# One transfer order on SyncE, and another order of VectorE's list, in a graph attention with two kernels and layernorm

## The edit

Three things change. SyncE issues the loads of `x_blocks` too, which ScalarE issued at the end of its list; each group's blocks come in two halves of two graphs with semaphores of their own, the first half after the transposed half's trip and the scale rows, the second after the stores. The loads of x for the residual move from before the trip to behind it. VectorE takes the low part of the fourth value chunk and the sum `kt_whole` earlier, and sets the three masked edges between the low parts of T's chunks 0 to 3, which stood after all three before. ScalarE's `split_k` and `exp_g` move accordingly.

```diff
-                for q in range(P // Q):
-                    sp.dma_start(x_blocks[q * Q:(q + 1) * Q],
-                                 x_group[:, :, q * P:(q + 1) * P].rearrange("b (j p) d -> p (b j) d", p=Q))\
-                        .then_inc(blocks_loaded[q], 16)
+                for q in range(P // Q):
+                    sp.dma_start(x_blocks[q * Q:(q + 1) * Q, half * GB * C // 2:(half + 1) * GB * C // 2],
+                                 x_group[2 * half:2 * half + 2, :, q * P:(q + 1) * P]
+                                 .rearrange("b (j p) d -> p (b j) d", p=Q)).then_inc(blocks_loaded[half][q], 16)
...
-            def transfers(g, parity, y_before=None, x_before=None):
-
-                if x_before is not None:
-                    for b in range(GB):
-
-                        sp.wait_ge(y_stored[b], 16 * (g - DEPTH))
-                        sp.dma_start(x_nodes[1 - parity][:, b], x_before[b]).then_inc(x_loaded[1 - parity][b], 16)
+            def transfers(g, parity, y_before=None, x_before=None, x_next=None):
+
                 if g is not LAST:
                     turn_over(g)
                     scale_to_rows(g)
...
+                if x_next is not None:
+                    sp.wait_ge(xt_turned, GB * (g + AHEAD) + 2)
+                    blocks_of(x_next, 0)
+                if x_before is not None:
+                    for b in range(GB):
+
+                        sp.wait_ge(y_stored[b], 16 * (g - DEPTH))
+                        sp.dma_start(x_nodes[1 - parity][:, b], x_before[b]).then_inc(x_loaded[1 - parity][b], 16)
...
                     coef_to_rows(g)
                 if y_before is not None:
                     store(g - DEPTH, parity, y_before)
+                if x_next is not None:
+                    sp.wait_ge(xt_turned, GB * (g + AHEAD + 1))
+                    blocks_of(x_next, 1)
...
-                exp_g(g)
+                if before:
+                    split_k(g - 1)
                 for t in range(NT):
                     split_t(g + 1, t)
-                    if t == 1 and before:
-                        split_k(g - 1)
+                    if t == 0:
+                        exp_g(g)
...
-                if x_next is not None:
-                    load_blocks(g + AHEAD + 1, x_next)
...
-                if b == 0:
+                if b % 2 == 0:
                     for q in range(P // Q):
-                        dve.wait_ge(blocks_loaded[q], 16 * (g + 1))
+                        dve.wait_ge(blocks_loaded[b // 2][q], 16 * (g + 1))
...
                 split_v(g, parity, 2)
+                if ahead:
+                    turn_x(g + AHEAD, 2)
+                if before:
+                    sum_k(g - 1)
                 add_s(g)
+                split_v(g, parity, 3)
                 add_d(g, before)
                 mask_l(g)
-                split_v(g, parity, 3)
-                if before:
-                    sum_k(g - 1)
-                edges_g(g)
-                edges_lt(g, before)
-                edges_gt(g)
                 for t in range(NT):
                     split_t(g + 1, t)
-                    if t == 1 and before:
-                        split_k(g - 1)
-                    if t == 2 and ahead:
-                        turn_x(g + AHEAD, 2)
+                    if t == 0:
+                        edges_g(g)
+                    if t == 1:
+                        edges_lt(g, before)
+                    if t == 2:
+                        edges_gt(g)
                     if t == 3:
+                        if before:
+                            split_k(g - 1)
                         coefficients(g)
                         turn_coef(g, not before)
-                    if t == 5 and ahead:
+                    if t == 4 and ahead:
                         turn_x(g + AHEAD, 3)
```

More of the change, by code:

```diff
@@ L192, in attention_layernorm @@
         x_loaded = [[sem(f"x_loaded{i}_{b}") for b in range(GB)] for i in range(2)]
-        blocks_loaded = [sem(f"blocks_loaded{q}") for q in range(P // Q)]
+        blocks_loaded = [[sem(f"blocks_loaded{half}_{q}") for q in range(P // Q)] for half in range(2)]
         y_stored = [sem(f"y_stored{b}") for b in range(GB)]
@@ L238, in _, with blocks_of @@
         def _(sp):
-            def blocks_of(x_group):
+            def blocks_of(x_group, half):
                 for q in range(P // Q):
-                    sp.dma_start(x_blocks[q * Q:(q + 1) * Q],
-                                 x_group[:, :, q * P:(q + 1) * P].rearrange("b (j p) d -> p (b j) d", p=Q))\
-                        .then_inc(blocks_loaded[q], 16)
+                    sp.dma_start(x_blocks[q * Q:(q + 1) * Q, half * GB * C // 2:(half + 1) * GB * C // 2],
+                                 x_group[2 * half:2 * half + 2, :, q * P:(q + 1) * P]
+                                 .rearrange("b (j p) d -> p (b j) d", p=Q)).then_inc(blocks_loaded[half][q], 16)
             for k in range(C):
@@ L248, in _ @@
             sp.dma_start(wg_raw[:], by_rows(w_grav)).then_inc(wg_loaded, 16)
-            blocks_of(x[0:GB])
+            for half in range(2):
+                blocks_of(x[0:GB], half)
             sp.dma_start(wo_raw[:], by_rows(w_o)).then_inc(wo_loaded, 16)
@@ L255, in _ @@
             sp.wait_ge(xt_turned, GB)
-            blocks_of(x[GB:2 * GB])
+            for half in range(2):
+                blocks_of(x[GB:2 * GB], half)
             sp.wait_ge(wot_made, C)
@@ L259, in _ @@
                 sp.dma_start(x_nodes[0][:, b], x[b]).then_inc(x_loaded[0][b], 16)
+            sp.wait_ge(xt_turned, 2 * GB)
+            for half in range(2):
+                blocks_of(x[2 * GB:3 * GB], half)
             x_pairs = x.rearrange("(i q b) n d -> i q b n d", q=2, b=GB)
@@ L296, in coef_to_rows @@
                              coef_dram.rearrange("v n -> (v n)").partition_broadcast(P)).then_inc(coef_loaded, 16)
-            def transfers(g, parity, y_before=None, x_before=None):
+            def transfers(g, parity, y_before=None, x_before=None, x_next=None):
+                if g is not LAST:
+                    turn_over(g)
+                    scale_to_rows(g)
+                if x_next is not None:
+                    sp.wait_ge(xt_turned, GB * (g + AHEAD) + 2)
+                    blocks_of(x_next, 0)
                 if x_before is not None:
@@ L304, in transfers @@
                         sp.dma_start(x_nodes[1 - parity][:, b], x_before[b]).then_inc(x_loaded[1 - parity][b], 16)
+                if g is 0:
+                    sp.wait_ge(w_lo_made, 3 * C)
+                    for b in range(GB):
+                        sp.dma_start(x_nodes[1][:, b], x[GB + b]).then_inc(x_loaded[1][b], 16)
                 if g is not LAST:
[L306 to L309, removed]
-                        for b in range(GB):
-                            sp.dma_start(x_nodes[1][:, b], x[GB + b]).then_inc(x_loaded[1][b], 16)
                     coef_to_rows(g)
@@ L320, in _ @@
                 transfers(g, g % 2, y_before=group(y, g - DEPTH) if g >= DEPTH else None,
-                          x_before=group(x, g - 1) if g > DEPTH else None)
+                          x_before=group(x, g - 1) if g > DEPTH else None, x_next=group(x, g + AHEAD + 1))
             with sp.Fori(0, ROUNDS) as i:
-                transfers(2 * i + HEAD, 0, y_before=y_pairs[i + 1, 0], x_before=x_odd[i, 0])
-                transfers(2 * i + HEAD + 1, 1, y_before=y_pairs[i + 1, 1], x_before=x_pairs[i + 2, 0])
+                transfers(2 * i + HEAD, 0, y_before=y_pairs[i + 1, 0], x_before=x_odd[i, 0], x_next=x_pairs[i + 3, 1])
+                transfers(2 * i + HEAD + 1, 1, y_before=y_pairs[i + 1, 1], x_before=x_pairs[i + 2, 0],
+                          x_next=x_pairs[i + 4, 0])
             for g in range(NG - TAIL, NG):
-                transfers(g, g % 2, y_before=group(y, g - DEPTH), x_before=group(x, g - 1))
+                transfers(g, g % 2, y_before=group(y, g - DEPTH), x_before=group(x, g - 1),
+                          x_next=group(x, g + AHEAD + 1) if g + AHEAD + 1 < NG else None)
             for b in range(GB):
@@ L564, in split_wot @@
                 hi_of(wot_hi[:, k], ring[k][:]).then_inc(wot_hi_made, 1)
-            def load_blocks(g, x_group):
-                act.wait_ge(xt_turned, GB * g)
-                for q in range(P // Q):
-                    act.dma_start(x_blocks[q * Q:(q + 1) * Q],
-                                  x_group[:, :, q * P:(q + 1) * P].rearrange("b (j p) d -> p (b j) d", p=Q))\
-                        .then_inc(blocks_loaded[q], 16)
             split_w(wl_hi, wl_raw)
@@ L592, in _ @@
                 split_t(0, t)
-            load_blocks(AHEAD, x[AHEAD * GB:(AHEAD + 1) * GB])
             for d in range(C):
@@ L635, in centre, with iteration @@
                                      accum_out=ln_square[:, b:b + 1]).then_inc(centred, 1)
-            def iteration(g, parity, before=2, ahead=True, x_next=None):
+            def iteration(g, parity, before=2, ahead=True):
```

(11 more changed lines are left out.)

## What the kernel has to compute

```python
z_l = einsum('bnd,ed->bne', h, W_lang);  z_g = einsum('bnd,ed->bne', h, W_grav);  v = einsum('bnd,ed->bne', h, W_V)
zn  = z_l / maximum(norm(z_l), EPS)
A_l = maximum(einsum('bnd,bmd->bnm', zn, zn), 0) * not_eye
sq  = sum(z_g * z_g);  d2 = maximum(sq + swapaxes(sq) - 2 * einsum('bnd,bmd->bnm', z_g, z_g), 0)
A_g = exp(-d2 / (2 * sigma * sigma)) * not_eye
K_l, K_g = (A * causal_mask / maximum((A * causal_mask).sum(-1), EPS) for A in (A_l, A_g))
K   = w_l * K_l + (1 - w_l) * K_g
out = einsum('bnd,ed->bne', einsum('bnm,bmd->bnd', K, v), W_O)
x   = layernorm(x + out)
```

## Where the time went without the edit

| | |
|---|---|
| median of three runs (lowest, highest) | 1207.08 us (1206.85, 1210.7) |
| profiled execution: its time, its span | 1212.79 us, 1211.0 us |
| TensorE busy, matmuls | 1129.0 us, 93% of the span |
| VectorE busy / ScalarE / GpSimd | 908.6 us / 528.5 us / 495.3 us |
| mean granted TensorE clock | 0.974 of full speed |
| TensorE idle just before L346 (projections, aggregates) | 54.6 us, of which 51.8 ended by a low part of T (L704) |
| VectorE idle before `s_l` (L841), ended by the transposed half's landing | 83.9 us over 31 groups |
| DMA queues | q1 36.3% and q10 11.7% of 16 engines' span; 134 GB/s |
| `x_blocks` loads, issued by ScalarE | 120 of 256 KB, 8.0 us from issue to landing |

### Its profile

How to read it: one execution, slowest core, us unless ns; L and a number is a source line. 1 busy time by engine, 2 the same in 40 slices (tenths; PEclk the granted TensorE clock), 3 DMA queues, 4 the chain that set the end, 5 groups by cost and what they waited for, 6 DMA issues and landing times.

```text
span 1211.0 us, 19718 instructions
## 1 busy us (share of the span) xinstructions
PE 1129.0 (93%) x5569; PEld 948.7 (78%) x5569; DVE 908.6 (75%) x1784; ACT 528.5 (44%) x996; POOL 495.3 (41%) x1047
## 2 busy tenths in 40 slices
PE   8999999989999999999999999999999999999993
PEld 7878878877878878788778787887878878777872
DVE  4568777877777878777787777787877788777765
ACT  4333443444443445344445344354434444444444
POOL 1133454334454435354435355443535433435521
PEclk9999999999999999999999999999999999999996
DMA  9242355443456444365543355554446554345323
GB/s 234 47 118 75 78 166 164 142 112 117 127 165 164 142 124 108 123 163 165 152 128 110 119 151 165 156 147 118 105 133 165 165 143 119 124 108 166 131 88 139
DMA packets 141294, 162.41 MB, mean 134 GB/s; under 512 B 13008, under 2 KB 94544, under 8 KB 141264
## 3 DMA queue, kind: packets, MB, share of 16 engines
q1 hardware_dynamic: 77904, 130.58, 36.3%
q10 hardware_dynamic: 63360, 31.46, 11.7%
HBM read 112.00 MB, written 50.00 MB: 134 GB/s over the span
## 4 chain that ended last, share of the span: by engine, by line
PE 42%; DVE 24%; DMA 19%; issue 8%; SPq 4%; POOL 1%; ACT 1%; DVEq 0%; POOLq 0%; ACTq 0%
PE ring L346 27%; DMA turn_dram<-block_turned 9%; DMA whole_turned<-turn_dram 8%; PE gram_ps L380 5%; PE gram_ps L378 5%; PE gram_ps L379 5%; SPq L276 3%; DVE diag L809 3%; DVE m_l L869 2%; DVE t_lo L704 2%; DVE v_lo L704 2%; DVE block_turned L836 2%; DVE d_g L848 2%; DVE wl_raw L890 2%; DVE wg_raw L831 1%
## 5 line engine op out<-in xcount | busy, mean ns | idle before, releaser
L1146 POOL TENSOR_TENSOR xt_lo<-xt_whole,xt_hi 128x512 fp32r<-128x512 f32 x128 | 162.0, 1301 | 382.5 <-ACT xt_hi L530 382.5
L346 PE MATMUL ring<-xt_hi,u_hi 128*128 128x512 f32 x640 | 262.5, 410 | 54.6 <-DVE t_lo L704 51.8
L346 PE MATMUL ring<-xt_lo,u_hi 128*128 128x512 f32 x640 | 256.9, 401 | 0.0
L346 PE MATMUL ring<-xt_hi,u_lo 128*128 128x512 f32 x640 | 256.9, 401 | 0.0
L530 ACT ACTIVATE t_hi<-ring 128x512 fp32r<-128x512 f32 x256 | 150.1, 592 | 172.0 <-PE ring L346 168.0
L530 ACT ACTIVATE v_hi<-ring 128x512 fp32r<-128x512 f32 x128 | 76.5, 598 | 309.4 <-PE ring L367 309.4
L346 PEld LDWEIGHTS ring<-xt_hi,u_hi 128*128 128x128 f32 x640 | 124.7, 195 | 99.3 <-DVE t_lo L704 65.0
L365 PE MATMUL ring<-wvo_hi,xt_hi 128*128 128x512 f32 x512 | 199.8, 390 | 0.0
L366 PE MATMUL ring<-wvo_lo,xt_hi 128*128 128x512 f32 x512 | 199.6, 390 | 0.0
L367 PE MATMUL ring<-wvo_hi,xt_lo 128*128 128x512 f32 x512 | 199.2, 389 | 0.0
L704 DVE TENSOR_TENSOR t_lo<-ring,t_hi 128x512 fp32r<-128x512 f32 x256 | 167.7, 673 | 23.4 <-ACT t_hi L530 22.3
(11 more groups left out here) (150 smaller groups left out, 1873.9 us busy)
## 6 DMA issues: line engine op xcount, KB each, us to landing
x_blocks<-in_x ACTq DMA_DIRECT2D x120, 256.0 KB, 8.0
wo_raw<-in_x SPq DMA_DIRECT2D x64, 256.0 KB, 4.9
wv_raw<-in_x SPq DMA_DIRECT2D x64, 256.0 KB, 5.8
out_y<-wo_raw SPq DMA_DIRECT2D x64, 256.0 KB, 6.9
out_y<-wv_raw SPq DMA_DIRECT2D x64, 256.0 KB, 5.6
turn_dram<-block_turned SPq DMA_DIRECT2D x31, 512.0 KB, 3.2
whole_turned<-turn_dram SPq DMA_DIRECT2D x124, 128.0 KB, 3.0
wl_raw<-coef_dram SPq DMA_DIRECT2D x31, 512.0 KB, 5.3
```

The lines of the kernel that those rows point to most:

```text
L346: last = nc.tensor.matmul(out, lhsT, rhs, start=(n == 0), stop=(n == len(pairs) - 1))
L1146: nc.gpsimd.tensor_tensor(xt_lo[parity][:, :, b], xt_whole[b][:], xt_hi[parity][:, :, b].bitcast(F32), ALU.subtract).then_inc(xt_lo_made, 1)
```

## A guess before measuring

TensorE was taken to bound the kernel. Of 54.6 us idle and about 25 us clock loss, 60 us plus a few from value-chunk waits were taken: 1207 less 64 gives 1143 us, range 1124 to 1175.

## Measured

Change in run time: -7.1%.

| | before | after |
|---|---|---|
| median (lowest, highest), four runs each | 1208.89 us (1206.85, 1211.65) | 1123.23 us (1122.53, 1125.28) |
| ratio, 95% interval | | 0.9293, 0.9267 to 0.9319 |
| profiled execution: its time, its span | 1212.79, 1211.0 us | 1122.53, 1120.7 us |
| TensorE busy | 93% | 98% |
| mean granted clock | 0.974 | 0.992 |

The kernel is 85.7 us faster, at the low edge of the range (1124 us) and 0.8 us outside it.

What follows compares the result with a forecast made beforehand.

Steps and rivals of the forecast that it cites:

- The place of the stop: Before chunk 4 of T, TensorE waits for VectorE to take chunk 0's low part from its bank; 2.43 us in the group shown.
- The new list lets the first low part come in time: On VectorE, three edges and the sum for K leave its way; it ends near 610.7, ahead of TensorE's 612.3 us.
- The trip takes 2.65 us more often, and a microsecond stays lost in every second group: Colliding loads go behind the DRAM trip; with a late trip VectorE still reaches chunk 7 late, a microsecond per second group.
- The sum of 54.6 us idle and 25 us clock: TensorE's idle before the projections, 54.6 us, plus 1.7 us clock loss in every second group, about 25; three quarters of 80 taken.
- Slower because the second half of the blocks lands late: x's second half, issued behind the stores, lands late or delays the trip; 32 groups lose 1 to 1.5 us, 1245 us; slower 0.05.

## Afterwards

### Why the prediction had the stop right and fell 20 us short

The main cause of the result is that the first low part of T now comes before TensorE wants its bank. Counted from the issue of the transposed half's trip through DRAM, TensorE wants the bank at 13.7 us; before, the low part was ready only at 14.0 to 16.9 us and TensorE stood before chunk 4 of T, and now it is ready at 11.0. Two parts of the change bring this about, and each alone removes most of the stop. The first is the place of 1 MB of loads in SyncE's order. Before, the loads of x for the residual often went out just ahead of the 512 KB store that begins the trip; that store then took 4.3 to 5.0 us instead of 2.65, and everything on VectorE behind it came late. Moving only these loads behind the trip took the kernel from 1208.6 to 1133.1 us, 75.5 us, where the whole change saves 85.7. The second is VectorE's new list: alone, with the late trips left in place, it took the kernel from 1209.6 to 1142.8 us, 66.8 us.

- *The place of the stop*: right. The forecast said that TensorE is held where chunk 4 waits for the first low part of T. Of the 54.6 us of idle time before the projections none was left in the 27 groups from the fourth to the last but one.
- *The new list lets the first low part come in time*: right, and shown by the list alone: even with trips of 4.25 us on average chunk 4 no longer waited, and only the aggregates did, by 0.1 to 0.7 us at a time in 13 groups. With the whole change but the three edges ahead of the low parts again the kernel took 1141.9 us, so their spreading carries weight as well.
- *The trip takes 2.65 us more often, and a microsecond stays lost in every second group*: this step failed; it is the term of the sum that was mis-sized. The forecast kept a quarter of its 80 us, 20 us, for late trips, and no such loss came. The trip took 2.63 to 2.66 us in all 31 groups, since nothing large is issued just ahead of it any more, and VectorE was never late for the last chunks in the groups from the fourth to the last but one. Such a loss does exist beside late trips: with the new list and the old transfers the loop took 33.45 us a group against 32.95 with the whole change, 15 us in all. That this run's 1142.8 us falls so near the 1143 us forecast is in part chance: its trips were late in 27 of 31 groups and not in every second, and some 4 us of its time lie ahead of the first trip.
- *The sum of 54.6 us idle and 25 us clock*: 80 us, where the loop gave 86.6 (35.84 to 32.95 us a group). Two errors in it partly cancel. The clock fell in 12 groups, which at 1.7 us each makes 20 us and not 25. And a stop costs more than its idle time reads: where the edges stood first again, each stop read 0.32 us and cost 0.59, since the idle time counts from a modelled end and the first matmul after it ran at 0.34 us and not 0.23. By an estimate from this, 0.27 us more for each of the 38 stops before the projections makes 10 us, and 54.6, 20 and 10 are 85 us.
- *Slower because the second half of the blocks lands late*: did not come. The blocks, in transfers of half the size, landed 4.2 us after issue where they had taken 8.0, and VectorE did not wait for them in the groups from the fourth to the last but one.

The blocks' halves and their single queue with the rest matter little: with the new list and the residual's loads behind the trip, but the blocks whole on ScalarE's queue, the kernel took 1125.6 us against 1123.2, and the intervals overlap. The Trainium skill, "DMA: Bandwidth & Descriptors", section "Issuing engines are not separate DMA queues", says that transfers issued by different engines run on the same 16 DMA engines and interleave. The traces agree: with the new list and the blocks on ScalarE's queue the stores of y took 7.2 to 7.6 us to land, with one order 4.3 to 4.4, both on SyncE's queue.

All new transfers with the old list took 1147.1 us, 14 us more than the one move alone. The traces show VectorE's last masked edge at 1.78 us in the one and 0.68 in the other, with GpSimd's product starting just before it or just after; a masked edge that takes 1.8 us stands in 25 of the 27 groups from the fourth to the last but one of the one and in 5 of 27 of the other, and TensorE stops before chunk 4 in exactly these. The Trainium skill, "SBUF — State Buffer", section "SBUF: two separate sides", describes a port pair that VectorE's instructions with two SBUF inputs and GpSimd's share, which whichever starts first holds to its end. The two timelines agree with that order of starts. What stays open: moving GpSimd's product was not tried, and why the scale rows that it waits for land later with the one move alone (4.24 us after issue in the median, against 3.63) is not shown.

### What to carry to other kernels

Where a small round trip lies on the path that sets the end, look at what its queue was given in the microseconds before, and issue loads with slack behind it: such a move of four issues alone saved 75.5 us here, where the whole change saved 85.7. When two parts of a change act on one deadline, do not discount the sum for a lateness that one of the parts removes; ask for each part alone how far the deadline is then met. A stop of TensorE costs more than the idle time beside it, so compare periods of the loop too. And where a deadline is missed by half a microsecond, look for a single instruction that is slow in some groups only: with the old list and quick trips, one overlap of VectorE with GpSimd decided here whether a group stopped.

### What the runs showed of the hardware

A store of 512 KB took 2.65 us to its completion with nothing large issued ahead of it. Behind 1 MB of loads on the same queue it was done 1.2 to 1.3 us after the last of them had landed, in all 48 groups of the kernel before and of the new list alone in which that load landed 1.5 us or more after the store's issue; it then took 2.8 to 5.1 us. VectorE's masked product of 128x512 floats took 0.68 us, and up to 1.8 us where a product of GpSimd had just begun. After the 15 stops of TensorE of 2.4 us in the kernel before, the granted clock fell in 12 cases, to 0.55 to 0.68 on average over the 3.8 us from the restart (0.56 in the group shown, much of it at the lower of the two levels, 1.2 of 2.4 GHz), with seven or eight matmuls 0.4 us apart instead of 0.23; in the other three, and after the stops of 0.3 to 1.8 us in the loops of all runs, it stayed at 1.00.
